# Three weight tensors of a two-layer expert kernel begin at other byte offsets

## The diff under test

wi, fc1 and fc2 each get one tensor for both halves (hi and lo) with 16 spare elements, and the halves begin 4, 12 and 2 elements (16, 48 and 8 bytes) inside it. The size of the tensor is still a multiple of 64 bytes more, so all other tensors keep their offset modulo 64. No instruction is added or left out; only addresses differ. The folded w (`w2_hi`, `w2_lo`) and the factors (`a1`, `b1`, `f2`) are as they were.

```diff
+        def held(name, k, n, past):
+
+            t = sb(name, [P, 2 * k * n + 16], f32r)
+            return [t[:, past + i * k * n:past + (i + 1) * k * n].rearrange("p (k n) -> p k n", k=k) for i in range(2)]
+
...
-        wi_hi, wi_lo = (sb(f"wi_{s}", [P, NJ, DC * FJ * P], f32r) for s in ("hi", "lo"))
+        wi_hi, wi_lo = held("wi", NJ, DC * FJ * P, 4)
...
-        fc1_hi, fc1_lo = (sb(f"fc1_{s}", [P, FC, D], f32r) for s in ("hi", "lo"))
-        fc2_hi, fc2_lo = (sb(f"fc2_{s}", [P, FC, F2W], f32r) for s in ("hi", "lo"))
+        fc1_hi, fc1_lo = held("fc1", FC, D, 12)
+        fc2_hi, fc2_lo = held("fc2", FC, F2W, 2)
```

## What the kernel has to compute

```python
# B = 8 rows, T = 256 tokens, D = 256, hidden F = 1024, all float32
# layer 0, with low-rank factors (common and one of 8 experts for each row), ALPHA = 2
hidden = x @ wi.T + ALPHA * (x @ common_a.T) @ common_b.T + ALPHA * (x @ A[id].T) @ B[id].T
hidden = relu(hidden)
x = x + hidden @ wo.T + ALPHA * (the same two low-rank terms of hidden)
# layer 1: 192 shared outputs, and 64 of one of 16 experts for each row
h = gelu(x @ fc1_w.T + fc1_b)
x = x + concat([h @ fc2_w.T + fc2_b, h @ experts_w[id].T + experts_b[id]])
```

## The kernel as it stood

| | |
|---|---|
| time, median of 3 runs | 209.04 us (208.54 to 209.17) |
| the profiled execution's own time | 208.53 us |
| its span | 206.8 us |
| TensorE, matmuls (PE) | 202.6 us busy, 98%, x1085 |
| TensorE, weight loads (PEld) | 173.4 us busy, 84% |
| VectorE (DVE) | 139.9 us busy, 68% |
| ScalarE (ACT) | 117.6 us busy, 57% |
| granted TensorE clock, mean | 1.0 |

### One profiled run, no edit

The page is one execution under the profiler, slowest core; times in us unless marked ns, Lnnn a source line. Parts: engine busy times, 40 slices in busy tenths (PEclk is TensorE's granted clock), DMA queues, the critical chain, the costliest instruction groups (busy, mean ns, idle before and its releaser), DMA issues.

```text
span 206.8 us, 3071 instructions
## 1 busy us (share of the span) xinstructions
PE 202.6 (98%) x1085; PEld 173.4 (84%) x1085; DVE 139.9 (68%) x226; ACT 117.6 (57%) x193; POOL 0.2 (0%) x4
## 2 busy tenths in 40 slices
PE   7999999999999999999999999999999999999994
PEld 2788888888888898888888898888889988988894
DVE  0678996889787598686484878669477566526602
ACT  3579954858767356359293783056673536277700
POOL 0000000000000000000000000000000000000000
PEclk9999999999999999999999999999999999999999
DMA  5789742049000451160006050300105000001102
GB/s 181 280 269 356 256 142 77 0 161 286 10 0 0 125 189 41 60 172 28 0 0 200 10 195 0 100 0 0 50 0 157 0 0 0 3 0 51 52 0 101
DMA packets 8753, 18.35 MB, mean 89 GB/s; under 512 B 2274, under 2 KB 2786, under 8 KB 8610
## 3 DMA queue, kind: packets, MB, share of 16 engines
q1 hardware_dynamic: 8592, 18.04, 26.9%
q10 hardware_dynamic: 146, 0.13, 0.3%
HBM read 16.07 MB, written 2.10 MB: 88 GB/s over the span
## 4 chain that ended last, share of the span: by engine, by line
PE 96%; DMA 2%; ACT 0%; DVE 0%; issue 0%
PE ps_b L471 11%; PE ps_c L340 7%; PE ps_c L341 7%; PE ps_c L342 7%; PE ps_d L341 7%; PE ps_d L340 7%; PE ps_d L342 7%; PE ps_a L374 6%; PE ps_a L378 6%; PE ps_a L382 6%; PE ps_b L482 6%; PE ps_a L396 3%; PE ps_w L454 3%; DMA x_raw<-x_dram 2%; PE ps_c L429 2%; PE ps_w L342 1%
## 5 line engine op out<-in xcount | busy, mean ns | idle before, releaser
L1258 DVE TENSOR_TENSOR g_lo<-g_full,g_hi 128x512 fp32r<-128x512 f32 x28 | 19.1, 689 | 13.3 <-ACT g_hi L944 13.1
L915 ACT ACTIVATE w_hi<-w_sum 128x512 fp32r<-128x512 f32 x24 | 14.8, 627 | 22.9 <-DVE w_sum L1238 14.4
L934 ACT ACTIVATE g_full<-ps_c,bias_sb 128x512 f32<-128x512 f32 x32 | 21.9, 685 | 9.2 <-PE ps_c L342 9.2
L925 ACT ACTIVATE h<-ps_a 128x512 fp32r<-128x512 f32 x26 | 15.2, 599 | 20.1 <-PE ps_a L396 18.3
L341 PE MATMUL ps_d<-g_lo,fc_hi 128*128 128x256 f32 (+1 forms) x80 | 25.7, 321 | 0.0
L340 PE MATMUL ps_d<-g_hi,fc_hi 128*128 128x256 f32 (+1 forms) x80 | 25.7, 321 | 0.0
L471 PE MATMUL ps_b<-h,w_hi 128*128 128x512 f32 x96 | 25.6, 390 | 0.0
L342 PE MATMUL ps_d<-g_hi,fc_lo 128*128 128x256 f32 (+1 forms) x80 | 25.6, 320 | 0.0
L341 PE MATMUL ps_c<-x_lo,fc_hi 128*128 128x512 f32 x64 | 25.0, 391 | 0.0
L340 PE MATMUL ps_c<-x_hi,fc_hi 128*128 128x512 f32 x64 | 25.0, 391 | 0.0
L342 PE MATMUL ps_c<-x_hi,fc_lo 128*128 128x512 f32 x64 | 24.9, 389 | 0.0
(11 more groups left out here) (151 smaller groups left out, 369.2 us busy)
## 6 DMA issues: line engine op xcount, KB each, us to landing
b_raw<-b_dram SPq DMA_DIRECT2D x7, 512.0 KB, 3.3
f_raw<-f_dram SPq DMA_DIRECT2D x6, 480.0 KB, 4.4
expert_raw<-experts_in_dram SPq DMA_DIRECT2D x8, 256.5 KB, 3.2
x_raw<-x_dram SPq DMA_DIRECT2D x8, 256.0 KB, 3.9
out_dram<-x SPq DMA_DIRECT2D x7, 256.0 KB, 2.1
wo_raw<-wo_dram SPq DMA_DIRECT2D x4, 256.0 KB, 4.5
raw<-fc_dram SPq DMA_DIRECT2D x1, 1024.0 KB, 7.4
raw<-wi_dram SPq DMA_DIRECT2D x3, 256.0 KB, 4.3
```

What stands on the lines that cost most here:

```text
L934: act.activation(g_full[:, k % 2, :], ps_c[k % 2][:, :], ACT.Gelu, bias=bias1_sb[:, k:k + 1])\
L1258: dve.tensor_tensor(lo, g_full[:, k % 2, :], f(hi), ALU.subtract).then_inc(g_ready, 1)
```

## A guess before measuring

TensorE, busy without a gap, was taken to bound the kernel. Of 672 x 13.3 ns = 8.9 us lost at weight changes, about a quarter, 2.2 us, would leave the path, giving 206.9 us, range 203.6 to 210.2 us.

## On the chip

Change in run time: +0.59%.

The changed kernel takes 210.08 us (median of 20 runs, 209.88 to 212.34) where the kernel before takes 209.04 us (median of 20 runs beside them). The ratio is 1.0059, with a 95% interval of 1.0043 to 1.0076: slower by about 0.6%, or 1.2 us. A gain of 1% had been forecast.

The account below looks back on a forecast made before the run.

Parts of the forecast that it names:

- A gain of 1%: Whole kernel: predicted 206.9 us, 2.2 us less; chance 0.46 for faster, 0.30 for within 0.3%.
- TensorE bounds the kernel: Between 50 and 100 us TensorE is busy for all 50.00 us, so time is matmuls times distance between starts.
- Rounding into tensors that begin at other offsets: Writes into wi, fc1, fc2: VectorE and ScalarE, 38.99 and 30.16 us busy of 50, absorb a few ns more.
- Where weights and moving data lie relative to each other: In the matmuls of wi, fc1, fc2: can decide whether weight reads and the moving stream collide, within 13.3 ns each.
- A quarter of the 13.3 ns: Matmuls of wi, fc1, fc2: about a quarter of their 8.9 us loss was expected to go, 2.2 us.
- Both lengths lose the same 13.3 ns: Matmuls with 512 columns (227 against 213.3 ns) and 256 (120 against 106.7): the loss belongs to the change of weights.
- 672 matmuls: The matmuls the change was said to alter: wi 192, fc1 192, fc2 288; their whole loss 8.9 us.
- Slower at 210.1 us: Rival: weights inside a 64-byte line touch nine lines, 1.7 ns x 672 = 1.1 us more; chance 0.24 for slower.

Follow-up runs that it names:

- run 234: Not a follow-up run: in the kernel before, distances between starts after 256 columns go 234, 236, 228, 232, 231 ns, then stay at 227.

## Review

### Why the prediction was wrong

The main cause: in the kernel before all weights and moving data lie at the same place (distance 0 modulo 256 bytes), and the matmuls with 512 columns settle at 226.7 ns from start to start. The change moves wi, fc1, fc2 and the low-rank factor a2 away from the data that they are multiplied with, by its offsets and just as much by the 64 spare bytes of each tensor, and the stream mostly stays above 226.7 ns. TensorE has no idle time, so each nanosecond counts. In the changed kernel the 512-column matmuls of fc1, wi, w and fc2 stand 2.4 to 3.1 ns further apart in the mean (230.4 to 231.5 ns), 1.7 us in sum, against 0.3 us that the 256-column ones of fc2 give back. With fc1 alone at 48 bytes the kernel is 0.50% slower, and fc1's own 190 distances hold 0.91 of the 0.95 us by which its trace is longer. With the spare elements alone and no offset it is 0.64% slower.

w is still at distance 0 from h in the changed kernel. Its 0.41 us of the 1.7 is carried over from the stretches ahead of it: at 121 us w goes 232, 233, 230 and then 227, 227, 226, 227, 227 ns, so it settles as before, but it more often has to. Distance 0 is also not enough by itself: with fc1 and its moving data x1 both 48 bytes further, fc1 stayed at 231.5 ns.

Point by point:

- TensorE bounds the kernel, so that its distances between starts are the time: right. In the 50 us from 50 to 100 it is busy for 50.00 us before and after, with 277 and 274 matmuls.
- Rounding into tensors that begin at other offsets costs nothing on VectorE and ScalarE: right. They are busy for 139.7 and 117.4 us, 139.9 and 117.6 before. The one new wait of TensorE for ScalarE in the changed kernel's trace (0.19 us near 58 us) is in no other trace, not even in that of the kernel with the offsets alone.
- Where weights and moving data lie relative to each other changes what a matmul costs: right. fc1 went from 228.0 to 232.8 ns when it alone was moved 48 bytes, and wi from 228.8 to 233.0 when it was moved 64 bytes from x. It is not the whole, as the shared step of 48 bytes shows.
- A quarter of the 13.3 ns that each matmul takes above its columns would go: this step failed. It had the wrong sign for 512 columns, where up to 4.8 ns were added, and the right one for 256 columns, where 1.6 ns went in the change and 3.7 ns with fc2 alone at 8 bytes. The trace of before held no row with another distance, so neither the sign nor the quarter had support. What it did hold was a warning: after each stretch of 256 columns the distances run 234, 236, 228, 232, 231 and then stay at 227. That 227 was a settled state, and no layout of these runs found a better steady one for 512 columns, so there was more to lose than to win there.
- Both lengths lose the same 13.3 ns, so the loss belongs to the change of weights: wrong as a basis for the sum. The two are equal only in the kernel before and once the stream has settled (226.7 and 120 ns). They move in opposite directions when the distance changes (fc2 at 8 bytes: +2.6 ns with 512 columns, -3.7 with 256), so they are not one fixed cost.
- The change alters the place of wi, fc1 and fc2 and nothing else, 672 matmuls: wrong. The spare elements move w, h, x1 and g too. The factor a2 and h, both without an offset, came to lie 128 bytes apart and went from 227.2 to 233.8 ns. "Modulo 64" hid this: distances of 64 and 128 bytes are 0 modulo 64 and cost as much as the offsets do (233.0 and 234.6 ns, against 232.8 with fc1 at 48 bytes), and only 256 was harmless.
- Slower at 210.1 us, because weights inside a line of 64 bytes touch nine lines instead of eight: the time was met by coincidence, the mechanism not. No run shows a line of 64 bytes. Steps of whole 64 bytes cost as much as the offsets, and wi, 16 bytes inside, ran 12 matmuls in a row at 226.7 ns in the changed kernel, at 90 us:

```profile
91.04 0.39 PE L387 MATMUL ps_a<-x_hi,wi 128*128 128x512 f32 x1
91.27 0.39 PE L379 MATMUL ps_a<-x_hi,wi 128*128 128x512 f32 x1
91.49 0.39 PE L383 MATMUL ps_a<-x_lo,wi 128*128 128x512 f32 x1
91.72 0.39 PE L387 MATMUL ps_a<-x_hi,wi 128*128 128x512 f32 x1
```

The same pair ran at 233 ns at 113 us. At 90 us fc2 with 512 columns ran ahead of it, at 113 us a stretch of 256 columns. So one layout can run at more than one pace, and the runs fit that which one a stretch falls into depends on what ran ahead of it; none tested it alone.

What stays open: why. The prediction took the 13.3 ns for reads of weights and of moving data that get in each other's way. Costs that depend on their distance fit that, but no run shows the reads themselves. Also open is why fc1 and x1, moved together by 48 bytes, stay at 231.5 ns, where moved together by 64 they settle at 227.

The Trainium skill says in "SBUF — State Buffer", "Who interferes with whom", that TensorE's two read ports, one for the moving operand and one for the loading of weights, are independent. The measured distances here depend on where the two operands lie relative to each other (227.2 ns for a2 by h at distance 0, 234.6 at 128 with the spare elements alone), so the pace does depend on both together, and the measurement decides. Whether it is the ports that make it so, no run shows.

The Trainium skill gives in "TensorE: Matmul & The Clock Gate", "Wait — 56ns, not 53.3ns?", N / 2.4 GHz plus about 2.5 ns from start to start once warm, measured as 215.7 ns for 512 columns. This kernel, with 4-byte weights and data, does not come near: 226.7 ns is the settled pace before, and no layout had a faster one. The same section gives 426.7 ns for 512 columns at the slow clock. The bf16 warm-up, at 427 ns from start to start, agrees with that figure, though the profile's row from 0 to 5 us has 1.00 as the granted clock.

### What to carry to other kernels

Where TensorE has no idle time and fp32r matmuls change weights each time, keep weights and the moving data they meet at the same place modulo 256 bytes, with all pairs that follow each other at one place, and look at the addresses of every tensor when one is padded: 64 spare bytes in each of three tensors cost 0.6% here. A shared step of 64 bytes was harmless for the moved pair once settled (227 ns), one of 48 bytes was not (231.5 ns). For 256-column matmuls a distance of 8 bytes was better than 0 (116 against 120 ns), while it cost 2.6 ns with 512 columns, so a layout is measured by shape, from start to start, and not by a rule. A cost that looks fixed in a trace may be a settled state: look at how the distances get there after a break before promising to lower it.

### What the runs showed that was not expected

The distances between starts are reproducible almost to the nanosecond from one kernel to another, as long as the places are the same: with 256 unused bytes put between fc1 and x1, the 18 matmuls of fc1 near 92 us began with 234, 236, 228, 232, 231, 227, 227, 226, as before. In the kernel before each step from 256 to 512 columns starts this sequence anew, and costs some 28 ns over six matmuls (234 + 236 + 228 + 232 + 231 + 227 = 1388 against 6 x 226.7 = 1360 ns). The step back to 256 columns returns about 7 ns of it: the first two distances are 113 or 114 and 119 ns in place of 120. The matmuls of a2 by h in the changed kernel alternate between two cases, one pair at 230 and 227 ns and the next at 241 and 240 ns, with the same operands' places in both.
